# Attention and a dequantised product on eight cores: seven of a head's eight items of P transposed by DMA instead of TensorE

### What is the reference?

```python
xn = _layernorm(x)                          # x: 4 x 2048 x 4096
q  = (xn @ Wq).reshape(B, S, 32, 128)       # 32 heads
k, v = split(xn @ Wkv)                      # one K and one V for all heads
scores = einsum('bqhd,bkd->bhqk', q, k) * scale + slopes * rel   # causal
attn = einsum('bhqk,bkd->bqhd', softmax(scores), v)
W = ((w_q - 128) * scales_per_32)           # 4096 x 4096, int32 in
out = x + attn.reshape(B, S, H) @ Wo + xn @ W.T
```

### What does the change do?

All items but j = 7 are transposed by `dma_start_transpose`, issued from the SP queue in the order of the items, from `pb` straight into `pt`. `pb` grows to eight slots, one for each item of a head; `mx`, `sm` and `rc` grow likewise. The V products wait for the transfers' semaphores. Item 7 stays on TensorE, in two halves in two consecutive steps, through one PSUM bank `psP`. Q has two PSUM banks. ScalarE copies Q and the V products out of PSUM, which VectorE did. The lag from scores to V product grows by a step, and the scratch space for DMA descriptors falls to 8192 bytes. The parts below are, in order: sizes and tiles, the SP queue, ScalarE (exponential, copies), TensorE's V product.

```diff
-LAG = 4
+LAG = 5
+def on_pe(j):
+    return j == 7
+P_OFF = [256 * sum(_j + 1 for _j in ORDER[:_i]) for _i in range(8)]
+NGR = 2 * NH
...
+SCRATCH = 8192
+    nc = bass.Bass("TRN2", target_bir_lowering=False, dynamic_dma_scratch_size=SCRATCH)
...
-    pb = at("pb", [128, 2 * 2048 + 2 * 1024], BF16, offset=O_PB)
+    pb = at("pb", [128, 36 * 256], BF16, offset=O_PB)
...
+        psP = st2.enter_context(nc.psum_tensor("psP", [128, 1024], BF16))
+        psQ2 = st2.enter_context(nc.psum_tensor("psQ2", [128, 512], F32))
...
+        def pt_blocks(j):
+            n = 2 * j + 2
+            if j >= 4:
+                return bass.AP(pt, (j - 4) * 128, [[18 * 512, 128], [512, n], [1, 128]])
+            return bass.AP(pt, 17 * 512 + (3 - j) * 128, [[18 * 512, 128], [-512, n], [1, 128]])
...
+            for g, (h, j) in enumerate(ITEMS):
+                if on_pe(j):
+                    continue
+                e.wait_ge(pn_ok, g + 1)
+                if h >= 1:
+                    e.wait_ge(av_ok, 2 * h - 1 if j >= 4 else 2 * h)
+                e.dma_start_transpose(out=pt_blocks(j), in_=p_slice(g, 256 * (j + 1))).then_inc(px_ld[g % 8], 16)
...
-                if g >= 4:
-                    e.wait_ge(pt_ok, GR0[g - 3])
+                if g >= 8:
+                    if on_pe(j):
+                        e.wait_ge(pt_ok, group_count(g))
+                    else:
+                        e.wait_ge(px_ld[g % 8], 16 * (g // 8))
...
+                        q_evict(*QG[i])
+                for k in range(2):
+                    if 0 <= g - LAG - k < NI and on_pe(ITEMS[g - LAG - k][1]):
+                        pt_evict(g - LAG - k, k)
                 if g < NI:
                     exps(g)
+                if g >= 8 and g % 8 == LAG - 1:
+                    av_evict(2 * (g // 8 - 1))
+                if g >= 8 and g % 8 == LAG:
+                    av_evict(2 * (g // 8 - 1) + 1)
...
-                e.wait_ge(pe_ok, GR0[8 * h + 7 + lo])
+                for k in range(8):
+                    if ORDER[k] >= 4 and not lo or ORDER[k] < 4 and lo:
+                        if on_pe(ORDER[k]):
+                            e.wait_ge(pe_ok, 2 * (h + 1))
+                        else:
+                            e.wait_ge(px_ld[k], 16 * (h + 1))
```

More of the change, by code:

```diff
@@ L71, in chunks_of, with group_count @@
     return [(0, n)] if n <= 1024 else [(0, 1024), (1024, n)]
[L74 to L80, removed]
+def on_pe(j):
+    return j == 7
+CH0 = [0]
 for _h, _j in ITEMS:
     CH0.append(CH0[-1] + len(chunks_of(_j)))
-    GR0.append(GR0[-1] + len(groups_of(_j)))
-NCH, NGR = CH0[NI], GR0[NI]
+NCH = CH0[NI]
+P_OFF = [256 * sum(_j + 1 for _j in ORDER[:_i]) for _i in range(8)]
+NGR = 2 * NH
+def group_count(g):
+    return 2 * (g // 8 + (1 if g % 8 > ORDER.index(7) else 0))
 Q_FILL = {4: [(0, 0)], 6: [(1, 0)], 8: [(0, 1)], 9: [(1, 1)], 10: [(2, 0)], 11: [(2, 1)],
@@ L132, in build_rel @@
     return out.astype(np.float32)
-BASE = 16512
+SCRATCH = 8192
+BASE = SCRATCH + 128
 O_XNT = BASE
@@ L143 @@
 O_PB = O_SB + 12288
-O_PT = O_PB + 12288
+O_PT = O_PB + 18432
 O_SM = O_PT + 18432
 def build_nc():
-    nc = bass.Bass("TRN2", target_bir_lowering=False)
+    nc = bass.Bass("TRN2", target_bir_lowering=False, dynamic_dma_scratch_size=SCRATCH)
     x_d = nc.dram_tensor("x", [S, D], F32, kind="ExternalInput").ap()
@@ L191, in build_nc @@
     lnmv = at("lnmv", [128, 2 * 4], F32, offset=O_SM + 2208)
-    mx = at("mx", [128, 4 * 2], F32, offset=O_SM + 2240)
-    sm = at("sm", [128, 4], F32, offset=O_SM + 2272)
-    rc = at("rc", [128, 4], F32, offset=O_SM + 2304)
+    mx = at("mx", [128, 8 * 2], F32, offset=O_SM + 2240)
+    sm = at("sm", [128, 8], F32, offset=O_SM + 2304)
+    rc = at("rc", [128, 8], F32, offset=O_SM + 2336)
     with ExitStack() as stk:
@@ L220, in build_nc @@
         qa_ok = sem("qa_ok")
-        qv_ok = sem("qv_ok")
         sc_ok = sem("sc_ok")
@@ L227, in build_nc @@
         pt_ok = sem("pt_ok")
+        px_ld = [sem(f"px_ld{i}") for i in range(8)]
         pe_ok = sem("pe_ok")
@@ L255, in q_bank @@
         def q_bank(i):
-            return psV if i < NQ1 and i % 2 == 1 else psQ
+            if i < NQ1:
+                return psV if i % 2 == 1 else psQ
+            return psQ2 if i % 2 == 1 else psQ
         def p_slice(g, n):
-            p0 = g // 2 % 2 * 2048 if g % 2 == 0 else 4096 + g // 2 % 2 * 1024
+            p0 = P_OFF[g % 8]
             return pb[:, p0:p0 + n]
+        def pt_blocks(j):
[3 more added lines that the diff above has]
+            return bass.AP(pt, 17 * 512 + (3 - j) * 128, [[18 * 512, 128], [-512, n], [1, 128]])
         def s_slice(g, a, b):
@@ L290, in sync_program @@
                         e.wait_ge(pt_ok, NGR)
+                        for i in range(8):
+                            if not on_pe(ORDER[i]):
+                                e.wait_ge(px_ld[i], 16 * NH)
                     if ob == 2:
@@ L380, in vector_program @@
             kt_evict(NT - 1)
[L382 to L386, removed]
             def row_min(g, k):
@@ L400, in row_min @@
                     e.wait_ge(mx_ok, c)
-                prev = BIG if k == 0 else mx[:, g % 4 * 2:g % 4 * 2 + 1]
+                prev = BIG if k == 0 else mx[:, g % 8 * 2:g % 8 * 2 + 1]
                 e.tensor_tensor_reduce(s_slice(g, a, b), psS[:, c % 2 * 1024:c % 2 * 1024 + b - a],
                                        rel[:, 2048 - n + a:2048 - n + b], -SLOPES[h], prev, ALU.add, ALU.min,
-                                       mx[:, g % 4 * 2 + k:g % 4 * 2 + k + 1]).then_inc(mx_ok, 1)
+                                       mx[:, g % 8 * 2 + k:g % 8 * 2 + k + 1]).then_inc(mx_ok, 1)
             def row_reciprocal(g):
                 e.wait_ge(ex_ok, g + 1)
-                e.reciprocal(rc[:, g % 4:g % 4 + 1], sm[:, g % 4:g % 4 + 1]).then_inc(rc_ok, 1)
+                e.reciprocal(rc[:, g % 8:g % 8 + 1], sm[:, g % 8:g % 8 + 1]).then_inc(rc_ok, 1)
             def normalise(g):
@@ L412, in normalise @@
                 e.wait_ge(rc_ok, g + 1)
-                e.tensor_scalar(p_slice(g, n), p_slice(g, n), rc[:, g % 4:g % 4 + 1], None,
+                e.tensor_scalar(p_slice(g, n), p_slice(g, n), rc[:, g % 8:g % 8 + 1], None,
                                 ALU.mult).then_inc(pn_ok, 1)
[L416 to L420, removed]
             def dequant_part(k):
@@ L430, in vector_program @@
             for g in range(NSTEP):
-                for i in range(NQ1, len(QG)):
-                    if q_upto(g - 2) < (i - NQ1 + 1) * 32 <= q_upto(g - 1):
-                        q_evict(i)
                 if g < NI:
@@ L441, in vector_program @@
                     normalise(g - NORM)
[L442 to L445, removed]
                 if QSTEPS <= g < QSTEPS + 4:
@@ L519, in exps @@
                 e.wait_ge(mx_ok, CH0[g + 1])
-                if g >= 4:
-                    e.wait_ge(pt_ok, GR0[g - 3])
-                e.activation(p_slice(g, n), s_slice(g, 0, n), AF.Exp, bias=mx[:, g % 4 * 2 + k:g % 4 * 2 + k + 1],
-                             scale=-1.0, accum_out=sm[:, g % 4:g % 4 + 1]).then_inc(ex_ok, 1)
+                if g >= 8:
[3 more added lines that the diff above has]
+                        e.wait_ge(px_ld[g % 8], 16 * (g // 8))
@@ L525, in pt_evict @@
+                e.activation(p_slice(g, n), s_slice(g, 0, n), AF.Exp, bias=mx[:, g % 8 * 2 + k:g % 8 * 2 + k + 1],
+                             scale=-1.0, accum_out=sm[:, g % 8:g % 8 + 1]).then_inc(ex_ok, 1)
             def pt_evict(g, k):
                 h, j = ITEMS[g]
-                i = GR0[g] + k
-                a, b = groups_of(j)[k]
+                i = group_count(g) + k
                 e.wait_ge(pt_ok, i + 1)
-                if k == 0 and g % 8 < 2 and h >= 1:
-                    e.wait_ge(av_ok, 2 * (h - 1) + 1 + g % 8)
@@ L532, in pt_evict @@
[L532 to L540, removed]
+                if k == 0 and h >= 1:
+                    e.wait_ge(av_ok, 2 * h - 1)
@@ new lines, in pt_evict, with av_evict @@
+                e.copy(bass.AP(pt, k * 8 * 512 + (j - 4) * 128, [[18 * 512, 128], [512, 8], [1, 128]]),
+                       psP[:].rearrange("p (i c) -> p i c", c=128)).then_inc(pe_ok, 1)
+            def av_evict(i):
+                h, lo = i // 2, i % 2
+                q0 = h * 1024 + (0 if lo else 512)
+                e.wait_ge(av_ok, i + 1)
+                e.copy(qat[:, q0:q0 + 512], psV[:]).then_inc(ao_ok, 1)
+            for g in range(NSTEP):
+                for i in range(NQ1, len(QG)):
+                    if q_upto(g - 2) < (i - NQ1 + 1) * 32 <= q_upto(g - 1):
+                        q_evict(*QG[i])
+                for k in range(2):
+                    if 0 <= g - LAG - k < NI and on_pe(ITEMS[g - LAG - k][1]):
+                        pt_evict(g - LAG - k, k)
@@ L551, in q_matmul @@
                         e.wait_ge(qa_ok, i - 1)
-                    if i >= NQ1:
+                    if NQ1 <= i < NQ1 + 2:
```

(33 more changed lines are left out.)

### What did one profiled run look like?

One profiled execution on the slowest core, in us unless ns is written; L12 is line 12 of the kernel. 1 busy time (PEld: TensorE's weight loads), 2 busy tenths in 40 slices (PEclk: granted clock), 3 DMA queues, 4 the chain that ended last, 5 costly groups with the idle time before them and its releaser, 6 DMA issues.

```text
span 1914.1 us, 29225 instructions; the slowest of 8 cores (1908.9 to 1914.1 us)
## 1 busy us (share of the span) xinstructions
PE 1812.6 (95%) x10709; PEld 956.1 (50%) x10896; DVE 871.5 (46%) x1737; ACT 741.3 (39%) x1004; POOL 52.0 (3%) x102
## 2 busy tenths in 40 slices
PE   2799899999999999999989999999999999999999
PEld 2566555555555555555544444444444444444444
DVE  4554277777777777777774312221222122122210
ACT  4666387777777777777774000000000000000000
POOL 0000000000000000000000000000000000000000
PEclk9889999999999999999999999999999999999999
DMA  9857321221221222122125854564465456545620
GB/s 246 238 190 189 66 36 33 45 39 30 45 45 23 45 45 34 34 45 44 25 45 95 176 106 105 127 134 97 108 134 122 101 115 135 113 101 124 134 66 22
DMA packets 30522, 174.94 MB, mean 91 GB/s; under 512 B 3504, under 2 KB 7600, under 8 KB 15792
## 3 DMA queue, kind: packets, MB, share of 16 engines
q0 software_dynamic: 14112, 102.80, 31.1%
q1 hardware_dynamic: 16272, 70.26, 10.5%
HBM read 259.06 MB, written 16.78 MB: 144 GB/s over the span
## 4 chain that ended last, share of the span: by engine, by line
PE 89%; issue 4%; ACT 2%; DVE 2%; DMA 2%; DVEq 0%; ACTq 0%; SPq 0%
PE psE L709 23%; PE psE L675 23%; PE psQ L557 19%; PE psV L670 6%; PE psT L652 6%; PE psS L638 5%; PE psKV L596 3%; DMA xblk<-x 2%; PE psV L557 2%; PE psT L573 2%; ACT xn_tm L484 1%; DVE qat L385 1%; DVE sb L402 1%; ACT pt L533 1%; ACT pb L522 0%
## 5 line engine op out<-in xcount | busy, mean ns | idle before, releaser
L675 PE MATMUL psE<-xnt,wit 128*128 128x512 bf16 x2005 | 447.3, 379 | 3.2 <-DVE wit L428 1.0
L557 PE MATMUL psQ<-xnt,wqs 128*128 128x512 bf16 x1794 | 431.0, 379 | 18.2 <-DVE qat L385 12.8
L709 PE MATMUL psE<-qat,wot 128*128 128x512 bf16 x2007 | 444.6, 379 | 2.2
L533 ACT COPY pt<-psT 128x1024 bf16<-128x1024 bf16 (+5 forms) x384 | 292.5, 796 | 142.0 <-PE psT L652 142.0
L522 ACT ACTIVATE pb<-sb,mx 128x2048 bf16<-128x2048 f32 (+7 forms) x256 | 322.1, 1258 | 49.3 <-DVE mx L402 47.9
L709 PEld LDWEIGHTS psE<-qat,wot 128*128 128x128 bf16 x2048 | 200.5, 98 | 241.5
L402 DVE CUSTOM_DVE_ANT_0 sb<-psS,rel_s 128x1024 f32<-128x1024 f32 (+3 forms) x256 | 261.4, 1021 | 130.1 <-PE psS L638 112.3
L675 PEld LDWEIGHTS psE<-xnt,wit 128*128 128x128 bf16 x2048 | 199.8, 98 | 240.0 <-issue 1.8
L455 DVE SCALAR_TENSOR_TENSOR wit<-wit,sct 128x4096 bf16<-128x4096 bf16 x31 | 137.2, 4425 | 318.8 <-DMA wit<-wqi 318.8
L557 PEld LDWEIGHTS psQ<-xnt,wqs 128*128 128x128 bf16 x1888 | 173.8, 98 | 180.8 <-issue 15.4
L464 DVE TENSOR_TENSOR xo<-psE,xo 128x512 f32<-128x512 f32 x64 | 41.2, 686 | 375.4 <-PE psE L675 375.4
(11 more groups left out here) (44 smaller groups left out, 604.1 us busy)
## 6 DMA issues: line engine op xcount, KB each, us to landing
xblk<-x SPq DMA_DIRECT2D x16, 2048.0 KB, 11.9
wqs<-wq POOLq DMA_DIRECT2D x32, 1024.0 KB, 8.5
wit<-wqi POOLq DMA_DIRECT2D x32, 1024.0 KB, 11.0
wot<-wo POOLq DMA_DIRECT2D x32, 1024.0 KB, 17.5
xo<-xT SPq DMA_DIRECT2D x32, 512.0 KB, 17.3
out<-xo SPq DMA_DIRECT2D x32, 512.0 KB, 13.4
wkvb<-wkv POOLq DMA_DIRECT2D x1, 2048.0 KB, 25.4
sct<-scales SPq DMA_DIRECT2D x32, 64.0 KB, 16.2
```

Of the source, the lines that this page charges most:

```text
L533: e.copy(bass.AP(pt, c0, [[18 * 512, 128], [512, b - a], [1, 128]]), psT[:, i % 2 * 1024:i % 2 * 1024 + (b - a) * 128].rearrange("p (i c) ...
L557: ins = e.matmul(q_bank(i)[:], wqs[:, w0:w0 + 128], xnt[:, dt * 1024 + qc * 512:dt * 1024 + (qc + 1) * 512], start=(dt == 0), stop=(dt == 31))
L675: return e.matmul(e_bank(ob, half), wit[ob % 3][:, dt * 128:(dt + 1) * 128], xnt[:, dt * 1024 + half * 512:dt * 1024 + (half + 1) * 512], ...
L709: ins = e.matmul(e_bank(ob, half), wot[ob % 4][:, h * 128:(h + 1) * 128], qat[:, h * 1024 + half * 512:h * 1024 + (half + 1) * 512], start ...
```

### How fast was the old version?

| | |
|---|---|
| time, median of 3 | 1915.44 us |
| profiled execution, its own time | 1915.61 us |
| its span (slowest core) | 1914.1 us |
| TensorE matmul busy | 1812.6 us, 95% |
| VectorE, ScalarE busy | 871.5 us, 741.3 us |
| share of the chain that ended last: TensorE, ScalarE, VectorE, DMA | 89%, 2%, 2%, 2% |
| matmuls of the P transposes (L652) | 2304, 175.7 us busy |
| copies of transposed P on ScalarE (L533) | 384, 292.5 us busy |

### What did the forecast say?

TensorE was taken to bound attention at 25.2 us a head; 3.1 us of transposes and perhaps 0.3 of Q wait saved, 0.4 given back, made 3.0 us over 31 heads, 93 us: 1822 us, range 1790 to 1915.

### What happened to the run time?

Slower: a run takes 0.53% more time than it did.

The changed kernel takes 1927.97 us (median) against 1915.32: ratio 1.0053, 95% interval 1.0033 to 1.0072. It is slower by half a per cent, where 5% less was forecast.

A forecast was written before the change was run, and what follows sets the result against it.

The forecast's parts named there:

- 3.0 us a head: TensorE's chain in attention: transposes save 3.1 us, the Q wait perhaps 0.3, 0.4 given back; 93 us over 31 heads.
- 0.4 us a head: Attention: time given back for two V products waiting on ScalarE's in-order copies and for the extra lag step.
- the one that judged the crossbar: DMA between V products in attention: 48 transposed blocks, 1.57 MB, have some 15 us of a 22 us head.
- 105 GB/s would do: Crossbar in attention: the rate said to suffice for 48 blocks, 1.57 MB, in some 15 us a head.
- The way to a slower kernel: Crossbar in attention: small packets hold transposes to 70 GB/s, 48 blocks take 22.5 us, kernel about 2030 us; slower: 0.22.

### Why was the prediction wrong?

The prediction forecast 1822 us by taking 3.0 us a head off TensorE; the kernel takes 1927.97 us, against 1915.32 before.

**The main cause.** In two of three heads (130 of 192, heads 3 to 26 of all cores), while the crossbar transposes run, a load of Q weights (2 MB read, 1 MB written) shares the same 16 DMA engines. Packets of the two queues then start about one for one, 8 KB against 256 bytes, so the transposes fall from about 900 to 22 packets a microsecond, for 6 to 8 us when the load lies wholly in their way. The next large V product waits for them. With these loads left out the kernel took 1859.35 us, 68.6 less; with the same loads held back until a head's transposes had landed it took 1869.29 us. So nearly all of the attention stage's gain was lost to loads that overlap with the transposes: on the slowest core the stage takes 790.0 us with the change, 792.8 before, and 722.1 with the change and without the Q loads.

The Trainium skill states in "DMA: Bandwidth & Descriptors", section "Queues, rings and completion order", that an engine goes round the queues it has work for packet by packet. The trace agrees: 25 and 25, 22 and 22, 20 and 20 packets in three successive microseconds. Whether what the Trainium skill calls a packet there, several descriptors together, is the record counted here, no run shows.

**The tail.** Two loads for the last stage hit the last head's transposes in the same way, which makes the stretch from the last scores to the output projection 30.2 us in place of 15.7. With these loads behind the transposes the stretch was 15.8 us and the kernel took 1913.16 us, 14.8 less. That stretch is why the kernel ended slower and not equal; the forecast gave 0.4 us a head for waits on ScalarE and a longer lag, and nothing for the tail. The two repairs, of the Q loads and of the tail's, were not run together.

**The step that failed** is the one that judged the crossbar. The next large V product needs 48 transposed blocks, 1.57 MB; the prediction said that "some 15 us are left in a head of 22" for them, and that "105 GB/s would do". That rate was met: 14 blocks, 0.46 MB, pass in about 2.25 us, some 204 GB/s, and without loads the last packet of a head's 48 blocks ends 13.4 us after the first issue, 117 GB/s with all waits between. But the 15 us were counted as free engine time, and other transfers were put at nothing. A Q weight load's packets mostly take 7 to 8 us from first to last when they meet the transposes, and they were not put into the window, though the page before shows 32 such loads (in SBUF 1024 KB each, and 8.5 us from issue to landing):

```profile
wqs<-wq POOLq DMA_DIRECT2D x32, 1024.0 KB, 8.5
```

13.4 us and such a load make more than 15. On average over all heads, hit or not, the 48 blocks took 16.1 us.

The Trainium skill expects 350 to 400 GB/s of a crossbar transpose ("Advanced Engine Details and Errata", section "X-Bar Transpose (TRN2)"). This case's trace shows about half, 204 GB/s for a transfer of 14 blocks that runs alone.

**The way to a slower kernel** was given in the prediction as a slow crossbar, 70 GB/s and 2030 us. The crossbar was not that slow; the time went on sharing the engines with another queue, and the kernel ended 106 us over the forecast, not 208.

**What TensorE gains** was forecast somewhat too high, at 3.0 us a head. From V product to V product, over heads 3 to 26 of all cores, a head took 25.0 us before and 22.7 with the change and without the Q loads, 2.3 less. Over 31 heads the missing 0.7 us are 22 of the 37 us between 1859.35 and 1822; the tail, still disturbed in that run (32.7 us in place of 15.7), has 17 more, and attention began 2.8 us earlier. Which term of the 3.0 us was too large wasn't tried.

**A second cost of the waits** was not foreseen: after some of them, in which the engine was idle, the granted clock of TensorE falls, from 1.00 (2.4 GHz) towards its lower level (1.2 GHz). The V product behind one wait took 4.57 us in stretches with a mean granted clock of 0.87 and 0.79, and another one 2.97 at 1.00. From 350 to 860 us the mean clock is 0.97, with the loads left out 1.00. In this stretch the V products' 480 matmuls were busy for 10.8 us more than before; these are the rows before (L670) and after (L697):

```profile
L670 PE MATMUL psV<-pt,vt 128*128 128x512 bf16 x480 | 84.5, 326 | 0.0
L697 PE MATMUL psV<-pt,vt 128*128 128x512 bf16 x480 | 95.3, 353 | 37.2 <-DMA pt<-pb 35.1 <-issue 1.8 <-ACT qat L552 0.4
```

That is about 0.5 us a head, an estimate from these two rows; no run took the clock alone.

### What carries over to other kernels?

When work moves from an engine to DMA, draw up the DMA engines' time for the same stretch as well: every other transfer that can start there counts with its full engine time, and here an 8 KB stream took nearly all of it from 256-byte packets (22 a microsecond left of about 900). Order the bulk loads behind the latency-bound transfers with a semaphore; here that recovered 58.7 of 1928 us without a byte less, while smaller packets for the same load, 1 KB in place of 8, recovered nothing (1933.25 us). Look at the tail as well, where the next stage's prefetches start just when the last results are awaited.

### What was not expected of the hardware?

- A DMA transpose's issue on the SP queue takes 1.2 to 1.7 us in the median, by its size of 2 to 14 blocks, with no Q loads beside it (single ones 2.6), and up to 11.0 us on the slowest core of the changed kernel, where loads share the engines; the next issue in the queue starts only after it.
- A transpose's first packet starts about 1.1 us after its issue begins, and its 256-byte packets take 18 ns each in the median with no load beside them; 14 blocks pass in about 2.25 us.
- With 1 KB packets against 256-byte ones the two queues still started about as many packets each, 102 and 102 a microsecond in the median; the transposes ended no sooner, and the load was under way for about 10 us in place of 5.6.
